# Keys and values of a causal attention made inside the routed part ahead of it, and its combining stage taken out

## The diff under test

The combining stage is removed. The context is loaded anew at the start of the prologue, into the tile that the attention before used; the weights of keys and values are loaded further ahead. TensorE makes the eight key products and thirteen value products in the prologue, between the router's own; ScalarE copies them out; the values leave through a ring of four tiles that SyncE stores after the first loads of W1. The keys are cut into parts by VectorE in the loop, one operation for each of 32 tiles, and stored once in four tiles. The slot table is made in two: token numbers in the prologue (2 columns instead of 5), the gates in the loop, after the first product. The first two gathers are issued in the prologue. The statistics are taken by the normalisation, as the rows arrive.

```diff
@@ route_ahead @@
+    wk, wv = (keep.enter_context(nc.sbuf_tensor(f"heads_{n}", [P, DB, D], F32)) for n in ("wk", "wv"))
...
+             (wk[:], w_kT, kv_weights_loaded), (wv[:], w_vT, kv_weights_loaded)]
@@ route_to_two, prologue @@
-            NV = 5
+            NV = 2
+            V_BUFS = 4
+            value_ring = [sb(f"value_ring{h}", [P, D]) for h in range(V_BUFS)]
...
                 def _(sp):
+                    sp.dma_start(contextT[:], context).then_inc(context_loaded, 16)
...
                     for h in range(2):
                         load_W1(sp, h, h)
                         load_b2(sp, h, h)
+                    for n in range(KT):
+                        sp.wait_ge(kv_kept, UNITS + n + 1)
+                        sp.dma_start(v_dram[0:ksize[n], n, :], value_ring[n % V_BUFS][0:ksize[n], :]).then_inc(value_stored[n % V_BUFS], 16)
+                    for h in range(V_BUFS):
+                        sp.wait_ge(value_stored[h], (KT + V_BUFS - 1 - h) // V_BUFS * 16)
...
                 def _(pe):
+                    def key_product(n):
+                        o, c, size = units[n]
+                        if n >= 4:
+                            pe.wait_ge(kv_kept, n - 3)
+                        for b in range(DB):
+                            last = nc.tensor.matmul(banks[:, n % 4, 0:size], wk[:, b, o * P:(o + 1) * P], contextT[:, b, c:c + size],
+                                                    start=(b == 0), stop=(b == DB - 1))
+                        last.then_inc(kv_ready, 1)
+
+                    def value_product(n):
+                        m = UNITS + n
+                        pe.wait_ge(kv_kept, m - 3)
+                        for b in range(DB):
+                            last = nc.tensor.matmul(banks[0:ksize[n], m % 4, 0:D], contextT[:, b, n * P:n * P + ksize[n]], wv[:, b, :],
+                                                    start=(b == 0), stop=(b == DB - 1))
+                        last.then_inc(kv_ready, 1)
...
+                    pe.wait_ge(context_loaded, 16)
+                    for n in range(2):
+                        key_product(n)
...
+                    for n in range(2, UNITS):
+                        key_product(n)
+                    LATE = 4
+                    for n in range(KT - LATE):
+                        value_product(n)
+                    find(0)
+                    for n in range(KT - LATE, KT):
+                        value_product(n)
+                    find(1)
...
                 def _(pool):
+                    pool.wait_ge(take_ready, 1)
+                    pool.wait_ge(hat_stored, GROUPS * 16)
+                    for k in range(2):
+                        gather(pool, k)
...
                 def _(act):
+                    def keep_product(m):
+                        act.wait_ge(kv_ready, m + 1)
...
+                            if n >= V_BUFS:
+                                act.wait_ge(value_stored[n % V_BUFS], n // V_BUFS * 16)
+                            nc.scalar.activation(value_ring[n % V_BUFS][0:ksize[n], :], banks[0:ksize[n], m % 4, 0:D],
+                                                 ACT.Identity).then_inc(kv_kept, 1)
...
@@ route_to_two, loop @@
                     for k in range(2, NT):
                         sp.wait_ge(product_ready, (k - 1) * 2)
                         load_W1(sp, k, k % 2)
...
+                        if k >= 10 and (k - 10) % 4 == 0 and (k - 10) // 4 < UNITS:
+                            store_keys(sp, (k - 10) // 4)
...
                     pe.wait_ge(W2_loaded, 16)
+                    pe.wait_ge(gate_info_ready, 1)
+                    for c in range(2 * TILES):
+                        last = nc.tensor.matmul(gate_ps[:].rearrange("p v n -> p (v n)"), hot_place[:, c, :],
+                                                gate_info[:, c, :, :].rearrange("p v n -> p (v n)"), start=(c == 0), stop=(c == 2 * TILES - 1))
+                    last.then_inc(gate_found_ready, 1)
                     steps(pe, step)
...
                 def _(dve):
+                    nc.vector.tensor_tensor(gate_info[:], hot_tile[:].unsqueeze(2).broadcast_to(CVN),
+                                            gate_parts[:].unsqueeze(3).broadcast_to(CVN), ALU.mult).then_inc(gate_info_ready, 1)
...
                         nc.vector.tensor_scalar(answer[h][:], plain[:], share[:, k:k + 1], None, ALU.mult).then_inc(answer_kept, 1)
+                        if 3 <= k < 3 + 4 * UNITS:
+                            cut_keys(k - 3)
@@ the whole third stage (ExitStack "combine") is deleted @@
...
@@ program @@
-            normalise(nc, "route_norm", X, xT, constants)
+            normalise(nc, "route_norm", X, xT, constants, arrived=slots_back)
```

More of the change, by code:

```diff
@@ L852, in route_tiles, with route_ahead @@
     return 2 * S // P + w["router_b"].shape[0] - 1
-def route_ahead(nc, keep, w):
+def route_ahead(nc, keep, w, w_kT, w_vT):
     E, FF, NT = w["router_b"].shape[0], w["W1"].shape[-1], route_tiles(w)
@@ L862, in route_ahead @@
     W2_loaded = keep.enter_context(nc.semaphore("route_W2_loaded"))
+    wk, wv = (keep.enter_context(nc.sbuf_tensor(f"heads_{n}", [P, DB, D], F32)) for n in ("wk", "wv"))
+    kv_weights_loaded = keep.enter_context(nc.semaphore("heads_kv_weights_loaded"))
     ahead = [(rw[:], w["router_W"], router_loaded), (rb[:], w["router_b"], router_loaded),
-             (W2[:].rearrange("p (e b) f -> p e b f", e=E), w["W2"], W2_loaded)]
-    return (rw, rb, W2, router_loaded, W2_loaded), ahead
+             (W2[:].rearrange("p (e b) f -> p e b f", e=E), w["W2"], W2_loaded),
+             (wk[:], w_kT, kv_weights_loaded), (wv[:], w_vT, kv_weights_loaded)]
+    return (rw, rb, W2, wk, wv, router_loaded, W2_loaded, kv_weights_loaded), ahead
 HEADS = 16
@@ L896, in heads_ahead, with route_to_two @@
     return k_dram, v_dram
-def route_to_two(nc, X, xT, ident, w, kept, heads, context, w_kT, w_vT):
+def route_to_two(nc, X, xT, ident, w, kept, heads, contextT, context, rows_back):
     constants = ident
@@ L910, in route_to_two @@
     NT = route_tiles(w)
-    rw, rb, W2, router_loaded, W2_loaded = kept
+    rw, rb, W2, wk, wv, router_loaded, W2_loaded, kv_weights_loaded = kept
+    k_dram, v_dram = heads
+    K = contextT.shape[-1]
+    KT = -(-K // P)
+    ksize = [min(P, K - P * k) for k in range(KT)]
+    units = [(o, c, min(512, K - c)) for o in range(DB) for c in range(0, K, 512)]
+    UNITS = len(units)
     BIG = 3.0e38
@@ L931, in route_to_two, with gather @@
         b2_loaded = [outer.enter_context(nc.semaphore(f"route_b2_loaded{h}")) for h in range(2)]
-        rows_back = [outer.enter_context(nc.semaphore(f"route_rows_back{g}")) for g in range(GROUPS)]
+        rows = [keep(f"rows{h}", [P, D]) for h in range(2)]
+        rows_loaded = [outer.enter_context(nc.semaphore(f"route_rows_loaded{h}")) for h in range(2)]
+        keys = keep("keys", [P, DB, K])
+        CH = [P, 2 * TILES]
+        NG = 3
+        hot_place = keep("hot_place", [P, 2 * TILES, P], BF16)
+        hot_tile = keep("hot_tile", [P, 2 * TILES, NT], BF16)
+        gate_parts = keep("gate_parts", [P, 2 * TILES, NG], BF16)
+        def gather(pool, k):
+            nc.gpsimd.indirect_dma_start(rows[k % 2][:], None, hat_dram,
+                                         bass.IndirectOffsetOnAxis(ap=take[:, k:k + 1], axis=0)).then_inc(rows_loaded[k % 2], 16)
         def expert_of(eng, k):
@@ L979, in route_to_two @@
             values = sb("values", [P, 2 * TILES, NV], BF16)
-            hot_place = sb("hot_place", [P, 2 * TILES, P], BF16)
-            hot_tile = sb("hot_tile", [P, 2 * TILES, NT], BF16)
             info = sb("info", [P, 2 * TILES, NV, NT], BF16)
@@ L987, in route_to_two @@
                 sem(n) for n in ("info_ready", "found_ready", "expert_ready", "own_ready", "owned", "stored"))
-            logit_ps = ctx.enter_context(nc.psum_tensor("route_logit_ps", [E, 4, 512], F32))
+            hat_stored, context_loaded = sem("hat_stored"), sem("context_loaded")
+            places_ready, take_ready = sem("places_ready"), sem("take_ready")
+            kv_ready, kv_kept = sem("kv_ready"), sem("kv_kept")
+            value_stored = [sem(f"value_stored{h}") for h in range(V_BUFS)]
+            banks = ctx.enter_context(nc.psum_tensor("route_banks", [P, 4, 512], F32))
+            logit_ps = banks[0:E]
             turned = ctx.enter_context(nc.psum_tensor("route_turned", [P, TILES, E], F32))
@@ L1005, in _ @@
                         sp.dma_start(hat_dram[g * GS:(g + 1) * GS, :].rearrange("(t p) d -> p t d", p=P),
-                                     hat[:, g * GT:(g + 1) * GT, :]).then_inc(stored, 16)
+                                     hat[:, g * GT:(g + 1) * GT, :]).then_inc(hat_stored, 16)
                     for g in range(GROUPS):
@@ L1020, in _, with find @@
                 def _(pe):
+                    def key_product(n):
[13 more added lines that the diff above has]
+                        last.then_inc(kv_ready, 1)
```

(106 more changed lines are left out.)

95 lines of the change are left out of this document (1 added, 94 removed).

## What the kernel has to compute

```python
def _L0_ffn_ref(x, router_W, router_b, ln_g, ln_b, W1, b1, W2, b2):   # H = 256, E = 8, FF = 4 * H
    logits = x @ router_W + router_b
    w, idx = jax.lax.top_k(logits, 2)
    w = jax.nn.softmax(w, axis=-1)
    gates = jnp.einsum('bske,bsk->bse', jax.nn.one_hot(idx, E, dtype=x.dtype), w)
    xhat = (x - mean) * jax.lax.rsqrt(var + EPS)
    h = xhat[:, :, None, :] * ln_g + ln_b
    a = jax.nn.gelu(jnp.einsum('bseh,ehf->bsef', h, W1) + b1, approximate=False)
    y = jnp.einsum('bsef,efh->bseh', a, W2) + b2
    y = y + x[:, :, None, :]
    return jnp.einsum('bseh,bse->bsh', y, gates)

def _L1_xattn_ref(q, k, v, w_q, w_k, w_v, w_o):                       # k = v = ctx_1024
    kh = jnp.einsum('btd,ed->bte', k, w_k)                            # 16 heads of 16
    vh = jnp.einsum('btd,ed->bte', v, w_v)
    ...
x = _layernorm(x + _L0_xattn_ref(x, ctx_1024, ctx_1024, L0_xattn_W_out), axis=-1)
x = _layernorm(x + _L0_ffn_ref(x, ...), axis=-1)
x = _layernorm(x + _L1_attn_ref(x, ...), axis=-1)
x = _layernorm(x + _L1_xattn_ref(x, ctx_1024, ctx_1024, ...), axis=-1)
```

## The kernel as it stood

| what | us |
|---|---|
| median of three runs | 2072.43 (2070.48 to 2073.59) |
| the profiled execution's own time | 2083.99 |
| its span in the profile | 2082.3 |
| busy TensorE matmul / VectorE / ScalarE / GpSimd | 1713.3 / 1174.4 / 894.8 / 558.9 |
| mean granted TensorE clock | 0.904 |

### Its profile

How to read it: one execution, slowest core, us unless ns; L and a number is a source line. 1 busy time by engine, 2 the same in 40 slices (tenths; PEclk the granted TensorE clock), 3 DMA queues, 4 the chain that set the end, 5 groups by cost and what they waited for, 6 DMA issues and landing times. The chain is left out here.

```text
span 2082.3 us, 31401 instructions
## 1 busy us (share of the span) xinstructions
PE 1713.3 (82%) x10283; PEld 1182.9 (57%) x10284; DVE 1174.4 (56%) x2152; ACT 894.8 (43%) x1656; POOL 558.9 (27%) x395
## 2 busy tenths in 40 slices
PE   5989999999769997399999656799998999832794
PEld 3347777777558995399999433233333333412573
DVE  5457787878544445411111134787887888768413
ACT  2477776776123333344444123066564656410011
POOL 0009998999401110033333003000000000000241
PEclk9789999999889999599999878599999999965697
DMA  2005565656240000466666433400202020020354
GB/s 74 3 10 120 117 125 107 122 111 128 56 199 0 0 0 12 152 203 205 195 197 194 139 90 114 158 2 3 56 3 56 3 56 2 2 81 0 113 165 126
DMA packets 89284, 182.01 MB, mean 87 GB/s; under 512 B 12530, under 2 KB 50252, under 8 KB 83516
## 3 DMA queue, kind: packets, MB, share of 16 engines
q1 hardware_dynamic: 63372, 136.69, 20.6%
q0 software_dynamic: 25792, 43.79, 11.8%
HBM read 120.06 MB, written 31.03 MB: 73 GB/s over the span
## 5 line engine op out<-in xcount | busy, mean ns | idle before, releaser
L1933 DVE TENSOR_REDUCE heads_partial<-heads_round 128x1 f32<-128x401 f32 (+11 forms) x715 | 370.1, 576 | 83.7 <-PE heads_round L1835 45.3
L590 POOL TENSOR_TENSOR mamba_read<-mamba_state,mamba_c_all 128x1024 f32<-128x1024 f32 x128 | 323.8, 2741 | 158.7 <-DVE mamba_state L570 155.9
L1917 ACT ACTIVATE heads_probs<-heads_scores 128x1024 f32<-128x1024 f32 (+4 forms) x296 | 260.3, 918 | 209.6 <-PE heads_scores L1864 107.6
L570 DVE TENSOR_TENSOR_SCAN mamba_state<-mamba_decay,mamba_a_log,mamba_ring 128x512 f32<-128x512 f32 x192 | 230.9, 1262 | 59.2 <-ACT mamba_decay L533 31.5
L1835 PE MATMUL heads_round<-heads_k,heads_q 96*128 96x401 bf16 (+11 forms) x715 | 226.8, 359 | 24.7 <-DVEq L1948 17.6
L533 ACT ACTIVATE mamba_decay<-mamba_dt,mamba_rate 128x512 f32<-128x512 f32 x256 | 184.3, 720 | 105.6 <-DVE mamba_state L570 101.4
L477 PEld LDWEIGHTS mamba_ring<-mamba_diag_b,mamba_x 128*128 128x128 f32 x1536 | 180.0, 192 | 26.3 <-issue 22.0
L477 PE MATMUL mamba_ring<-mamba_diag_b,mamba_x 128*128 128x128 f32 x1536 | 181.2, 275 | 2.2 <-issue 2.2
L1835 PEld LDWEIGHTS heads_round<-heads_k,heads_q 96*128 96x128 bf16 x715 | 63.3, 98 | 210.5 <-DVE heads_partial L1933 150.3
L1864 PE MATMUL heads_scores<-heads_q,heads_k 99*128 99x512 bf16 (+4 forms) x592 | 170.6, 359 | 5.3 <-issue 5.3
L489 PE MATMUL mamba_y_ps<-mamba_read,ident 128*128 128x512 f32 x288 | 139.4, 607 | 32.8 <-POOL mamba_read L590 32.8
(11 more groups left out here) (443 smaller groups left out, 2759.9 us busy)
## 6 DMA issues: line engine op xcount, KB each, us to landing
route_W<-in_L_ffn_W_dram SPq DMA_DIRECT2D x39, 1024.0 KB
mamba_inner<-mamba_read POOLq DMA_DIRECT2D x56, 512.0 KB
mamba_c_all<-mamba_spread SPq DMA_DIRECT2D x64, 256.0 KB, 3.3
heads_q<-heads_q SPq DMA_DIRECT2D x20, 384.0 KB, 5.7
heads_k<-heads_k SPq DMA_DIRECT2D x20, 300.2 KB, 8.2
route_b<-in_L_ffn_b_dram SPq DMA_DIRECT2D x39, 128.0 KB, 3.1
choice_W<-in_L_ffn_W1T_dram SPq DMA_DIRECT2D x8, 512.0 KB, 3.7
choice_W<-in_L_ffn_W3T_dram SPq DMA_DIRECT2D x8, 512.0 KB, 4.6
```

The costliest lines, as they stand in the source:

```text
L570: nc.vector.tensor_tensor_scan(state[p % STATES][:, u % PAIR, :], decay[u % DECAYS][:], ring[:, slot_of_unit[u] % RING, :], carry[:, n, m: ...
L590: nc.gpsimd.tensor_tensor(read[p % READS][:], state[p % STATES][:], c_all[k % 2][:].unsqueeze(1).broadcast_to([P, PAIR, C]), ALU.mult).the ...
L1917: nc.scalar.activation(probs[u % 2][0:m, 2 * p:2 * p + 2, c:512], scores[p][0:m, :, c:512], ACT.Exp, scale=SCALE).then_inc(probs_ready, 1)
L1933: V.reduce_max(partial[:, j * GT + t, c:c + 1], source[:, 0:size], AX_X).then_inc(piece_done, 1)
```

## Expected

Stages follow one another behind barriers, so a stage's loss is the program's gain, with the returned rows' arrival as the bound once combining is gone. Terms -47 + 2 + 2 + 4 = -39 us gave 2033 us, range 2021 to 2047.

## On the chip

Run time went down by 1.2%.

| | before | after |
|---|---|---|
| median, us (4 runs each) | 2071.45 (2067.95 to 2073.59) | 2048.86 (2045.05 to 2050.76) |
| ratio | | 0.9878, 95% interval 0.9862 to 0.9895 |
| span of the profile | 2082.3 | 2047.7 |
| mean granted TensorE clock | 0.904 | 0.909 |

What follows compares the result with a forecast made beforehand.

Steps and rivals of the forecast that it cites:

- The removed stage: Between the returned rows' load and the normalisation: without combining, the normalisation begins near 1174 instead of 1221.0, 47 us less.
- The bound behind it: At the normalisation's start: the returned rows' own arrival, about 1172 us, sets the end, last group's statistics two microseconds later.
- The prologue: End of the prologue: the block ends on the last value store, the first transpose coming about 2 us later, not earlier.
- The table was found: Slot table in the prologue: its second half stands behind thirteen value products, so it is found some 4 us later.
- the smaller table and the earlier gathers: VectorE's chain in the prologue: fewer columns, gates moved out and gathers not waiting for the barrier alone give 8 us.
- The gates' 32 matmuls: At the start of the loop: these matmuls on TensorE add about 2 us.
- the key stores: In the loop: eight stores of up to 0.8 MB share queues with W1, half a microsecond each, 4 us.
- The feared case: In the loop: key stores delay W1 and TensorE some 6 us, eight times; about 2077 us, chance of slower 0.02.

## Afterwards

### Why the prediction was right in direction and too large in size

The main cause of the gain is the combining stage's removal. With that stage left out of the kernel before and nothing put in its place, the kernel took 2030.5 us against 2077.22, ratio 0.9778; in every profile without the stage the time from the load of the returned rows to the normalisation falls from 57 to about 12.5 us. Of these 45 us the whole change keeps 22.6 in its first timed comparison (2048.86 against 2071.45 us, ratio 0.9878, which makes it 25) and 30.7 in its second (2044.33 against 2075.03, ratio 0.9855). The rest went in two places: 6.5 to 9.4 us in the prologue, where the value products and the waits for their stores stand ahead of the slot table, and 7 us in the attention of heads, far behind the change. The forecast was 39 us (2033 us, with 2021 to 2047 as the range), and the measured 2048.86 us lies just above that range. Term by term:

- **The removed stage was to bring 47 us; it brought 45.** The bound behind it was read wrongly, though: the forecast let the last rows' arrival set the end, some 8 us after their load, with only the last group's statistics behind it. The arrival was about as forecast (8.6 us after the first load was issued), but it isn't the bound: the next stage's program begins only 7.2 us after that load was issued, and all 16 statistics, 5.3 us, run after it. Statistics that used to fill a gap in the removed stage became time on the path.
- **The prologue was to cost 2 us; it cost 6.5 to 9.4.** This is the step that failed most within the change, and by size: the mechanism was the one forecast. The second half of the slot table stood on TensorE behind value products whose copies waited for a ring of four tiles, and the ring's stores were issued behind 2 MB of W1. The table was found 49.2 and 52.1 us after the logits, against 42.3 before the change, so 7 to 10 us later where the forecast had 4. What was underestimated is ScalarE's 11.8 us wait for the first store: 4.3 us until that store was issued behind the two loads of W1, and 7.5 until it had landed. With a ring of 13 tiles and the last wait moved behind the loop the same work cost less than before the change (first transpose after 47.0 us instead of 49.2), and the kernel took 2034.37 us, ratio 0.9796. With the values left out it was 42.9 us, so the smaller table and the earlier gathers bring 6.3 us of the 8 that the forecast gave them, and all of it is the table's: the stretch from the found table to the first transpose did not shrink (7.0 us before, 7.5 there).
- **The gates' 32 matmuls were to add 2 us, and the key stores 4; both cost nothing.** The loop takes 294.9 us in before and after. The gates' matmuls (1.89 us) fall into a pause of TensorE at the loop's start, where it waits for ScalarE's first Gelu and its table load; the fourth tile's transpose came 20.8 us after the first one before the change and 21.0 after it. The stores share the queues with W1, yet in the loop no matmul waited for a transfer. Allowing for them was a guess that no row supported.
- **The attention of heads, far behind the change and with the same code, became 7 us longer; the forecast had nothing for it.** Leaving it out of the sum had no reason given, and this is the second step that failed. It takes 545.3 and 545.7 us in two profiles of before, 552.7 and 552.9 in two of after. Behind the turn of its loop VectorE gets one instruction, and then waits another 5.8 us (4.5 in the second profile) for nothing that the profile shows. 64 idle instructions added to VectorE's stream in an earlier stage took that wait away: 546.0 us there, and 2038.19 us for the kernel against 2044.33. So the 7 us hang on where the change happened to put the loop's first instructions in the stream. The Trainium skill, page "Runtime: NRT & Kernel Launch", section "Instruction fetch mechanics", says that an engine's instruction memory is refilled in blocks of 256 instructions and holds two of them on most engines, that prefetch is purely sequential, and that "Branching breaks sequential prefetch": a branch to a page that isn't held stalls until that page is there. The trace agrees with it in kind: TensorE idles 4.6 to 6.6 us on issue at the turn in every profile, and VectorE's second wait goes when its stream is moved by a quarter of such a block. That the loop's head lies just ahead of a page's end in the kernel after is inferred from this, and was not read from the program or seen as a transfer.

With the second profile of before and the second of after, the sum closes: -4.4 us ahead of the change, +6.5 in the prologue, -0.1 in the loop, -44.1 for the stage, -0.1, +7.2 in the attention of heads, -0.1 behind it, together -35.1 in the span. The timed medians of that comparison are 30.7 us apart, because the profiled execution of before took 2.6 us more than the median beside which after was timed, and that of after 1.8 us less than its own. The 4.4 us ahead of the logits lie in a stretch to which the change adds only two loads of weights; over all eight profiles it lies between 812.3 and 820.7 us, and it is why the spans of a single pair of profiles can differ by 8 us for reasons outside the change. In the first comparison the stages (-44.9, +9.4, +7.4) would give some 28 us, and 22.6 to 25 were timed; that gap stays open.

The feared case, in which the key stores hold W1 back by 6 us eight times, didn't come about: the loop's time moved by no more than 0.1 us.

### What to carry to other kernels

Work moved off a stage of its own into another's idle engines is paid for where it stands in the order of that engine's program: before the next link of the critical chain, it brings its own waits with it. Put it behind that link, or give it as many buffers as it makes results and wait for its stores later (together these two took the prologue's loss away here). That a ring's stores should not be issued behind large loads in the same queue is suggested by the late first store, and was not tried alone. When two versions are compared, look also at the unchanged loops behind the change: if one is some microseconds longer with an idle stretch on issue behind its turn, instructions added or removed earlier in that engine's stream are the cause to test first.

### What the runs showed of the hardware

- At the one turn of the long loop in the attention of heads TensorE idles 4.6 to 6.6 us and VectorE 5.4 to 7.1 us, in all eight profiles. Not every loop pays this: in the routed part TensorE's loop over the tiles turns many times, and TensorE is busy 286 of 295 us. A further stretch of 4.0 to 5.8 us on VectorE appeared in the kernel after and in those built on it with the same instructions on VectorE, and went with 64 more ahead.
- A value store of 128 KB landed in 1.9 us at the median in the prologue of after, but the first four in 6.9 us at the median; the first, issued 1.5 us behind the second load of W1 (1 MB each), released ScalarE 7.5 us after it was issued (852.25 to 859.76). The Trainium skill, "DMA: Bandwidth & Descriptors", section "Two DMAs through the same engine are not ordered", says that within one queue of a DMA engine descriptors start in the order in which they were put there; the late first store agrees with that.
- Eight stores of keys, four transfers each (2.44 us of SyncE for one unit's four), added beside 1 MB of W1 for every tile of 7.25 us, did not lengthen the loop. Over the loop the mean transfer rate went from 183 to 199 GB/s:

```profile
868.00:1163.00 295.00, 286.09 (x1978) 269.22 (x1975) 47.92 (x119) 117.49 (x391) 104.10 (x77) 0.98 0.69 199
```

This row of the windows of after has the stretch, its length, busy time and instructions of the TensorE matmuls, weight loads, VectorE, ScalarE and GpSimd, then granted clock, share of the DMA engines, and GB/s.
